# Pair sums in groups of 16 tiles instead of 8, in a fused embedding, pair-product and MLP kernel

### What is the reference?

```python
e = jnp.stack([tbl_0[ids[:, 0]], ..., tbl_31[ids[:, 31]]], axis=1)   # 512 x 32 x 64, f32
p = e[:, ROW]                          # ROW, COL: the 496 pairs of fields
q = e[:, COL]
kp = jnp.einsum('bpj,ipj->bpi', p, kernel)        # a 64 x 64 matrix for each pair
z = jnp.sum(kp * q, axis=-1)                      # 512 x 496
h = jnp.concatenate([z, dense_ctx], axis=1)       # 512 x 512
h = jnp.maximum(h @ W_top1 + b_top1, 0.0)
h = jnp.maximum(h @ W_top2 + b_top2, 0.0)
y = h @ W_top3
```

### What does the change do?

A group of sums has 16 tiles instead of 8 and stands three steps behind its last tile instead of two. There are 15 product buffers instead of 8: ten of their own (the last four of which hold the second set of one-hots early on), and five in the memory of the early part behind the late weights. The first layer's output, which lay there, goes to the first two product buffers.

```diff
-PROD_BUFS = 8
+PROD_BUFS, PROD_OWN = 15, 10
...
-GROUP = 8
+GROUP = 16
...
-LAG = 2
+LAG = 3
...
-        prod = sb("prod", [P, PROD_BUFS, 2 * B])
+        prod = sb("prod", [P, PROD_OWN, 2 * B])
...
-                   (early[:, one_hot_at:], prod[:, PROD_BUFS - 4:, :].rearrange("p m n -> p (m n)"))]
+                   (early[:, one_hot_at:], prod[:, PROD_OWN - 4:, :].rearrange("p m n -> p (m n)"))]
...
-        h1_sb = early[:, h_at:h_at + NC1 * B].rearrange("p (c b) -> p c b", c=NC1)
-
-        rows_at = h_at + NC1 * B
+
+        h1_sb = prod[:, 0:NC1 // 2, :].rearrange("p m (c b) -> p (m c) b", c=2)
+
+        rows_at = h_at
...
+        late_at = rows_at + 3 * H2
+        prod_late = early[:, late_at:late_at + (PROD_BUFS - PROD_OWN) * 2 * B].rearrange("p (m n) -> p m n", n=2 * B)
...
+        def prod_of(n):
+            m = n % PROD_BUFS
+            return prod[:, m, :] if m < PROD_OWN else prod_late[:, m - PROD_OWN, :]
...
-                if n == PROD_BUFS - 4:
+                if n == PROD_OWN - 4:
                     dve.wait_ge(one_hots_used, ONE_HOT_BUFS)
+                if n == PROD_OWN:
+                    dve.wait_ge(one_hots_used, n_small)
```

More of the change, by code:

```diff
@@ L325, in row_sums @@
                 act.wait_ge(mults_made, mults_by[i])
-                rows = prod[:, product_no[i] % PROD_BUFS, :].rearrange("p (c j n d) -> p c j n d", c=2, j=2, d=D)
+                rows = prod_of(product_no[i]).rearrange("p (c j n d) -> p c j n d", c=2, j=2, d=D)
                 for c in (0, 1):
@@ L390, in product @@
                 n, step = product_no[i], order[i]
-                ps, to = slot_of(i), prod[:, n % PROD_BUFS, :]
+                ps, to = slot_of(i), prod_of(n)
                 dve.wait_ge(forms_made, n + 1)
-                if n == PROD_BUFS - 4:
+                if n == PROD_OWN - 4:
                     dve.wait_ge(one_hots_used, ONE_HOT_BUFS)
+                if n == PROD_OWN:
+                    dve.wait_ge(one_hots_used, n_small)
                 if n >= PROD_BUFS:
@@ L515, in sums @@
                     last = nc.tensor.matmul(z_ps[32 * strip:32 * strip + 32, :], select[:, u, :],
-                                            prod[:, product_no[i] % PROD_BUFS, half * B:(half + 1) * B],
+                                            prod_of(product_no[i])[:, half * B:(half + 1) * B],
                                             start=(u == 0), stop=(u == in_chunk - 1), skip_group_check=True)
```

### What did one profiled run look like?

How to read it: one execution, slowest core, us unless ns; L and a number is a source line. 1 busy time by engine, 2 the same in 40 slices (tenths; PEclk the granted TensorE clock), 3 DMA queues, 4 the chain that set the end, 5 groups by cost and what they waited for, 6 DMA issues and landing times.

```text
span 233.6 us, 4123 instructions
## 1 busy us (share of the span) xinstructions
PE 215.7 (92%) x1272; PEld 90.4 (39%) x1272; DVE 166.1 (71%) x175; ACT 132.4 (57%) x935; POOL 103.5 (44%) x110
## 2 busy tenths in 40 slices
PE   0588989799999999999999999899999999999995
PEld 0144433233434443334333344344334443333473
DVE  1699545587689778798689778798698788950043
ACT  2022222202899687945766379999979889921010
POOL 1788777777777777777777770000000000000000
PEclk9999999999999999999999999999999999999999
DMA  5999999111111111111111110000000000000000
GB/s 157 242 325 397 402 387 332 45 28 24 30 31 23 28 30 27 26 31 26 26 28 30 24 30 10 0 1 3 1 0 0 3 1 0 0 3 0 0 0 0
DMA packets 8956, 16.05 MB, mean 69 GB/s; under 512 B 3066, under 2 KB 3706, under 8 KB 8936
## 3 DMA queue, kind: packets, MB, share of 16 engines
q1 hardware_dynamic: 5334, 12.32, 15.9%
q0 software_dynamic: 3328, 3.41, 7.0%
q10 hardware_dynamic: 274, 0.07, 0.1%
HBM read 15.80 MB, written 0.00 MB: 68 GB/s over the span
## 4 chain that ended last, share of the span: by engine, by line
PE 62%; POOL 21%; issue 9%; DMA 3%; DVE 3%; DVEq 0%
PE slot L486 25%; PE z_ps L515 15%; POOL kept L312 14%; PE slot L495 9%; POOL gathered L312 7%; PE slot L531 6%; PE slot L565 3%; DVE prod L410 2%; PE slot L500 2%; DMA ids_sb<-ids 2%; PE f_ps L473 1%; DMA gathered<-tbl,ids_sb 1%; DVE prod L405 1%; PE f_ps L542 0%; DVE slot L431 0%
## 5 line engine op out<-in xcount | busy, mean ns | idle before, releaser
L410 DVE TENSOR_TENSOR prod<-slot,e_pair 128x1024 f32<-128x1024 f32 x92 | 108.2, 1216 | 36.8 <-PE slot L486 32.9
L331 ACT ACTIVATE prod<-prod 128x64 f32<-128x64 f32 x448 | 107.3, 242 | 23.8 <-DVE prod L405 23.5
L486 PE MATMUL slot<-e_pair,k_sb 64*128 64x512 f32 x368 | 93.1, 615 | 0.0
L331 ACT ACTIVATION_READ_ACCUMULATOR prod<-prod 128x1 f32 x448 | 84.1, 188 | 0.0
L312 POOL DMA_INDIRECT gathered<-tbl,ids_sb x72 | 70.8, 984 | 26.1 <-issue 21.6
L486 PEld LDWEIGHTS slot<-e_pair,k_sb 64*128 64x128 f32 x368 | 31.6, 186 | 42.1 <-DVE prod L410 17.8
L515 PE MATMUL z_ps<-prod,select 128*32 128x512 f32 x384 | 46.2, 598 | 1.3 <-DVE prod L410 1.3
L312 POOL DMA_INDIRECT kept<-tbl,ids_sb x32 | 32.0, 1000 | 9.7 <-issue 9.7
L342 ACT COPY e_pair<-f_ps 128x512 f32<-128x512 f32 x16 | 9.3, 580 | 47.7 <-PE f_ps L473 23.9
L405 DVE TENSOR_TENSOR prod<-slot,kept 128x1024 f32<-128x1024 f32 x28 | 34.1, 1216 | 2.0 <-PE slot L495 1.0
L495 PE MATMUL slot<-k_sb,e_pair 64*128 64x256 f32 x224 | 30.2, 388 | 0.6 <-issue 0.6
(11 more groups left out here) (32 smaller groups left out, 66.2 us busy)
## 6 DMA issues: line engine op xcount, KB each, us to landing
early<-tbl SPq DMA_DIRECT2D x6, 240.0 KB
gathered<-tbl,ids_sb POOLq DMA_INDIRECT x72, 2.4
early<-w SPq DMA_DIRECT2D x1, 1024.0 KB
k_sb<-k_pairs SPq DMA_DIRECT2D x1, 960.0 KB, 21.7
k_sb<-k_pairs SPq DMA_DIRECT2D x1, 896.0 KB, 21.1
k_sb<-k_pairs SPq DMA_DIRECT2D x1, 832.0 KB, 19.8
early<-small_ids SPq DMA_DIRECT2D x3, 256.0 KB
k_sb<-k_pairs SPq DMA_DIRECT2D x2, 384.0 KB, 10.0
```

Of the source, the lines that this page charges most:

```text
L331: last = nc.scalar.activation(rows[:, c, j, p, :], rows[:, c, j, p, :], ACT.Copy, accum_out=z_rows[:, 2 * q + j, at:at + 1])
L410: nc.vector.tensor_tensor(to.rearrange("p (f b) -> p f b", f=2), ps[:].rearrange("p (f b) -> p f b", f=2), other, ALU.mult).then_inc(mults ...
L486: last = nc.tensor.matmul(ps[:, f * B:(f + 1) * B], k_sb[rows, n, :], e_pair[rows, l, :], start=True, stop=True)
```

### What were the times without the change?

| what | us |
|---|---|
| median of three runs | 235.54 (235.35 to 236.94) |
| profiled execution: time / span | 235.74 / 233.6 |
| PE busy | 215.7 (92%) |
| DVE busy | 166.1 (71%) |
| ACT busy | 132.4 (57%) |
| POOL busy | 103.5 (44%) |
| PE in forms of blocks (L486) | 93.1 |
| PE in sums (L515) | 46.2 |
| PE in wide forms (L495) | 30.2 |

### What happened to the run time?

The kernel now needs 2.1% more time.

The changed kernel takes 240.58 us (median of four runs, 239.31 to 241.77) against 235.44 us, a ratio of 1.0206 (95% interval 1.0153 to 1.0258): slower, by 1.5 to 2.6%, and outside the forecast range of 232.0 to 237.3 us. The profiled execution took 240.86 us, its span is 239.0 us.

What follows compares the result with a forecast made beforehand. Bound by the later of TensorE alone (4.5 us saved, 1.7 us back: 232.7 us) and VectorE (132.7 against 133.4 us behind 75 us, last group 1.7 us longer: 235 to 236 us); predicted 235.0 us, range 232.0 to 237.3 us.

Steps and rivals of the forecast that it cites:

- TensorE's own work: Whole kernel: fewer round trips save 4.5 us, a moved group returns 1.7 us, so TensorE alone would give 232.7 us.
- VectorE's pace through the three PSUM slots: Behind 75 us: products come 1.14 us apart, slower than the 0.88 us forms; this limit gives 235 to 236 us.
- the idle VectorE: At each 16-tile pause: about 4.75 us against at most 2.25 us of products in slots; 2.5 us idle, nine times.
- VectorE's stretch from 75 us to its last product: 110.2 us busy plus 22.5 us of gaps make 132.7 us, against the 133.4 us it takes now.
- that the stretch behind 75 us starts as it did: End of the gathers: the only change counted was tiles 32 to 39's sums moving behind them, 1.7 us.
- one group's 1.7 us of sums: Tiles 32 to 39, summed at 67 us inside the gather-bound part, would move behind it and return 1.7 us.
- the last group is 1.7 us longer: Kernel's end: the last sum group stands behind the end of the products and adds 1.7 us.
- that TensorE streamed without waits: Behind about 72 us: TensorE streams without idle time, so the change can return only the cost of round trips.
- the price of a round trip: From forms to sums and back: some 0.5 us over plain streaming; 19 groups becoming 10 save about 4.5 us.
- that no wait for product buffers showed: Product buffers: no wait for one shows, so the extra buffers bring nothing by themselves.

### Why was the prediction wrong?

It forecast 235.0 us (within 1%) by two limits, TensorE's own work and VectorE's pace through the three PSUM slots that lie between them, and took the later one. The kernel takes 240.58 us against 235.44 us. The main cause is the group size: with the same lag, buffers and places but groups of 8 tiles the kernel takes 233.51 us, so groups of 16 cost 7.1 us. Of these, 4.34 us arise behind tile 48 (groups of 8 only up to there, 16 behind: 237.85 us), and about 4 us of the 4.34 are VectorE's pace: when VectorE multiplies only 512 of the 1024 columns of each block (the step whose matmuls fill one slot), the same two kernels take 229.63 and 229.98 us. The other 2.7 us arise ahead of tile 48, while the gathers run; they are not VectorE's pace, as with these halved products they are 3.1 us (233.09 us with groups of 16 from the start, against 229.98 us).

- **Right in kind, too small: the idle VectorE.** The forecast had a pause of 16 tiles empty the three slots and leave VectorE idle for 2.5 us, nine times. The trace shows nine idle times of 2.47 to 3.31 us behind 75 us, four of them 2.47 us. But their sum is 25.1 us and not 22.5 us: two end only with the sums (3.21 and 3.31 us), since the next product's buffer is still being read, and near the other three (2.66 to 3.05 us) stands a transpose or a diagonal step; that these make them longer was not tested. Four short ones add 1.6 us, which were not counted; two of these stand behind forms that waited for ScalarE's copy of a stage's fields. So VectorE's stretch from 75 us to its last product takes 138.0 us (111.3 busy, 26.7 idle), where the forecast had 132.7 us (110.2 busy, 22.5 idle); it was 133.6 us before. That is 5.3 us over the forecast, in a miss of 5.6 us; 1.0 us of it is work that the late start, told next, leaves behind 75 us.
- **Wrong: that the stretch behind 75 us starts as it did.** The forecast moved one group's 1.7 us of sums behind the gathers and had nothing else change there. That group did move, and the last group is 1.7 us longer, as forecast. But the longer wait for a gather (2.57 us instead of 1.35 us) was followed by half clock, and stage 8, the first behind the gathers, started 1.6 us later. With groups of 8 for the first 48 tiles the clock stayed whole there and 2.7 us came back. Runs of the changed kernel vary with the clock: the one with a mean clock of 1.000 took 239.31 us, the one at 0.993 took 240.3 us, those at 0.985 and 0.986 took 241.77 and 240.86 us. Even at a whole clock it is 3.9 us slower than the kernel before, so the clock is not the main cause. How the 2.7 us divide between the clock and the moved sums was not taken apart.
- **Wrong: that TensorE streamed without waits.** A page with hardly any idle time on TensorE was read so. With a block's product halved the kernel before took 229.70 us, 6.0 us less, and TensorE's busy time fell by 5.2 us (215.7 to 210.5 us) with the same instructions: its matmuls were already waiting for slots, and that lay inside their busy time.
- **Wrong: the price of a round trip from the forms, the blocks' matmuls, to the sums and back.** It was put at 0.5 us, in part because the block ahead of a group took 1.13 us against 0.88 us. That is no switch: 1.13 us is the spacing of VectorE's products, and in the changed kernel step after step takes it. With a block's product halved the block ahead of the sums takes 0.96 us. Merging two groups then saves about 0.33 us, an estimate: two groups of 1.85 us become one of 3.57 us (0.13 us), and a 0.96 us block ahead and one behind of about the same become plain ones of 0.86 us (0.1 us each). So by this estimate nine merged pairs gave TensorE 3 us to win, not 4.5 us.
- **Wrong: that no wait for product buffers showed, so that more of them bring nothing.** In the kernel before, VectorE waited for sums to release a buffer four times behind 75 us, 3.9 us in all. With the new lag and 15 buffers at groups of 8 these waits are gone and the kernel is 2.2 us faster than the one before; which of the two does it was not taken apart. With a block's product halved they bring nothing (229.63 against 229.70 us).

In one line: 2.2 us gained by lag and buffers, 2.7 us lost ahead of tile 48, 4.34 us behind it, which makes 4.9 us slower. This is no separate check, as it runs through the same medians; it differs from the 5.1 us measured directly only by the second median of the kernel before, 235.71 us.

### What carries over to other kernels?

When a fast producer feeds a slower consumer through a few slots, the producer's pause is best kept near the work that the slots hold. Here that is some 2.3 us (a group of sums began at 108.33 us, and VectorE worked on until 110.62 us); a group of 8 pauses for 1.85 us and one of 16 for 3.57 us, and the longer pauses lost more than their smaller number returned. Here a step whose time equalled the consumer's spacing was a wait, whatever the engine's busy share said; halving the consumer's work showed it. And work that fills a wait for loads is best kept short and early: batched here, it left the engine idle for 2.57 us instead of 1.35 us, and the granted clock fell behind that.

### What was not expected of the hardware?

The granted TensorE clock fell to half some 1.5 us after a 2.57 us wait had ended, with TensorE at work again, and stayed there until about 48 us; in the kernel before, a wait of 1.35 us at the same place left it whole. With groups of 8 and halved products it fell there too, behind a wait of 2.08 us (0.63 between 44 and 48 us). The changed kernel's slices show another drop at 24 us, behind a 2.52 us wait for the first gather; no sums had run by then, and with groups of 8 the same drop came behind a wait of 2.43 us, so it is not the groups' doing, and the next waits for gathers took it in. Matmul records keep a busy engine's look while slots are waited for: in the kernel before, the 368 records of the blocks' forms were busy 93.1 us, and 90.8 us with VectorE's products halved.
